# The graph stage's first relu as a DVE maximum with a constant, its bias product removed, in a new instruction order

### What is the reference?

```python
def _L2_gnn_ref(x, adj, Wg0, bg0, Wg1, bg1, Wih, Whh, bih, bhh):
    h = jax.nn.relu(jnp.einsum('ts,bsh->bth', adj, x @ Wg0 + bg0))
    h = jax.nn.relu(jnp.einsum('ts,bsh->bth', adj, h @ Wg1 + bg1))
    ...
    for p in range(1, MAX_SKIP + 1):
        nw = Tv // p
        wins = h[:, :nw * p, :].reshape(Bv * nw, p, Hd)
        last = _lstm_last(Wih[p - 1], Whh[p - 1], bih[p - 1], bhh[p - 1], wins)
        idx = jnp.arange(nw) * p + (p - 1)
        h = h.at[:, idx, :].set(last.reshape(Bv, nw, Hd))
    return h
```

### What does the change do?

The bias product of `w0` goes. It had put the bias B (feature by node) into the bank before the relu. As relu(a + B) = max(a, -B) + B, `y0` becomes a maximum with the constant -B, now on DVE, and the B left over is carried through the next weight: y1's addend becomes bg1 + B times Wg1, where it was bg1. Both constants are made once: PE's `brs` gives B, DVE's `nbrs` -B, PE's `brsW` (-B) times Wg1, DVE's `y1c` the sum. They use chain 0's bankB between its steps z3 and w0. All engines get a new `PLAN`; of it the steps of `gcn` and a few others are shown.

```diff
-        "pe": ["warm1", "warm0", "colsum"],
+        "pe": ["warm1", "warm0", "colsum", "brs", "brsW"],
...
-    "gcn": {"pe": ["q", "w0", "w1", "w2"], "act": ["qH", "y0", "hin"], "dve": ["qL", "y1", "hinL"]},
+    "gcn": {"pe": ["q", "w0", "w1", "w2"], "act": ["qH", "hin"], "dve": ["qL", "y0", "y1", "hinL"]},
...
+            "warm1": (1556,), "warm0": (5872,), "colsum": (8528,), "brs": (30402,), "brsW": (36623,),
...
-            "q": (37985, 41834, 49414, 59498), "w0": (42738, 43670, 53263, 62005), "w1": (44602, 46031, 57196, 64335),
-            "w2": (54894, 47985, 60402, 67000),
+            "q": (37985, 42533, 52995, 58298), "w0": (41834, 44451, 55297, 60805), "w1": (43547, 46288, 57394, 63601),
+            "w2": (52091, 48242, 59901, 65567),
...
-            "h2": (34599, 39581, 46615, 57388),
+            "h2": (34540, 39577, 51172, 56355),
...
-            "qH": (39088, 42937, 50517, 60601), "y0": (43942, 44803, 55664, 63240),
-            "hin": (56154, 49998, 61659, 68103),
+            "qH": (39088, 43636, 54098, 59401), "hin": (53194, 49345, 61004, 67455),
...
+        nbrs, y1c = sb("nbrs", [P]), sb("y1c", [P])
...
+        brs_bank = bankB[0]
...
+                if step == "nbrs":
+                    dve.wait_ge(*after_const("pe", "brs"))
+                    v.tensor_scalar(nbrs[:, :], brs_bank[:, 0:P], -1.0, None, ALU.mult).then_inc(done, 1)
+                if step == "y1c":
+                    dve.wait_ge(loaded["rows_bc"], 16)
+                    dve.wait_ge(*after_const("pe", "brsW"))
+                    v.scalar_tensor_tensor(out=y1c[:, :], in0=brs_bank[:, P:2 * P], scalar=-1.0, in1=rows_bc[:, 2, :],
+                                           op0=ALU.mult, op1=ALU.add).then_inc(done, 1)
...
+                if step == "y0":
+
+                    dve.wait_ge(*after_const("dve", "nbrs"))
+                    dve.wait_ge(*after("gcn", "pe", c, "w0"))
+                    v.tensor_tensor(y0[c], as_b(bankB[c]), over_b(nbrs[:, :]), ALU.max).then_inc(done, 1)
                 if step == "y1":
-                    dve.wait_ge(loaded["rows_bc"], 16)
+                    dve.wait_ge(*after_const("dve", "y1c"))
                     dve.wait_ge(*after("gcn", "pe", c, "w1"))
-                    v.tensor_tensor(y1[c], as_b(bankA[c]), over_b(rows_bc[:, 2, :]), ALU.add).then_inc(done, 1)
+                    v.tensor_tensor(y1[c], as_b(bankA[c]), over_b(y1c[:, :]), ALU.add).then_inc(done, 1)
...
-                if step == "y0":
-                    act.wait_ge(*after("gcn", "pe", c, "w0"))
-                    a(flat(y0[c]), bankB[c][:, :], ACT.Relu).then_inc(done, 1)
...
+                if step == "brs":
+                    pe.wait_ge(*after_const("dve", "rsL", "bgL"))
+                    pe.wait_ge(*after("front", "act", 0, "z3"))
+                    mm_(brs_bank[:, 0:P], bg_r[0:96, :], rs_r[0:96, :], start=True, stop=True).then_inc(done, 1)
+                if step == "brsW":
+                    pe.wait_ge(loaded["mats"], 16)
+                    pe.wait_ge(*after_const("dve", "nbrs"))
+                    mm_(brs_bank[:, P:2 * P], nbrs[:, :], Wg1, start=True, stop=True).then_inc(done, 1)
...
                 if step == "w0":
-                    pe.wait_ge(*after_const("dve", "rsL", "bgL"))
-                    mm_(as_b(bankB[c]), bg_r[0:96, :], over_b(rs_r[0:96, :]), start=True, stop=False)
+                    if c == 0:
+                        pe.wait_ge(*after_const("dve", "y1c"))
                     pe.wait_ge(*after_const("pool", "Wg0L"))
                     pe.wait_ge(*after("gcn", "act", c, "qH"))
-                    mm_(bankB[c][:, :], Wg0H[:, :], flat(qH[c]), start=False, stop=False)
+                    mm_(bankB[c][:, :], Wg0H[:, :], flat(qH[c]), start=True, stop=False)
...
                 if step == "w1":
-                    pe.wait_ge(*after("gcn", "act", c, "y0"))
+                    pe.wait_ge(*after("gcn", "dve", c, "y0"))
```

More of the change, by code:

```diff
@@ L72 @@
     "const": {
-        "pe": ["warm1", "warm0", "colsum"],
+        "pe": ["warm1", "warm0", "colsum", "brs", "brsW"],
         "act": ["fh0", "semH", "Wg0H", "W2H", "W1H"],
         "dve": ["half", "warm", "identr", "fst", "fag", "fve", "ebH", "in0", "ebL", "colsum", "rsL", "in1", "a_in",
-                "out0", "out1", "a_out", "biasH", "biasL", "W3H", "bgH", "bgL", "gb", "gbO", "gbIF", "W4H", "w1",
+                "out0", "out1", "a_out", "biasH", "biasL", "W3H", "bgH", "bgL", "nbrs", "y1c", "gb", "gbO", "gbIF", "W4H", "w1",
                 "w2", "maskr", "w2r", "w1r"],
@@ L107 @@
         "const": {
-            "warm1": (1556,), "warm0": (5872,), "colsum": (8528,),
+            "warm1": (1556,), "warm0": (5872,), "colsum": (8528,), "brs": (30402,), "brsW": (36623,),
         },
         "front": {
[L111 to L116, removed]
+            "outb": (8754, 12007, 16003, 19999), "inb": (9220, 12473, 16469, 20465),
+            "hT": (9725, 12939, 16935, 20931), "in": (10247, 14243, 17375, 21371),
+            "gates": (11111, 15107, 19103, 25511), "out": (13379, 18239, 22235, 31764),
+            "z0": (23099, 29352, 35573, 45238), "z1": (23624, 29877, 36098, 45763),
+            "z2": (24461, 30714, 36935, 47192), "z3": (24986, 31239, 37460, 47717),
+            "sem": (26407, 32628, 38889, 49146),
         },
         "gcn": {
-            "q": (37985, 41834, 49414, 59498), "w0": (42738, 43670, 53263, 62005), "w1": (44602, 46031, 57196, 64335),
-            "w2": (54894, 47985, 60402, 67000),
+            "q": (37985, 42533, 52995, 58298), "w0": (41834, 44451, 55297, 60805), "w1": (43547, 46288, 57394, 63601),
+            "w2": (52091, 48242, 59901, 65567),
         },
         "lstm": {
[5 rows of a table removed]
[5 rows of a table added]
         },
         "pair": {
-            "3.0xig": (84131, 91418), "3.0xfo": (85941, 92348), "3.1xig": (87286, 96945), "3.1xfo": (88216, 97875),
-            "3.1rig": (89146, 98805), "3.1rfo": (90282, 99941), "3.2xig": (92813, 101155), "3.2xfo": (93743, 103453),
-            "3.2rig": (94673, 104383), "3.2rfo": (95809, 105519),
+            "3.0xig": (83397, 90684), "3.0xfo": (86087, 92544), "3.1xig": (86552, 96211), "3.1xfo": (87482, 97141),
+            "3.1rig": (88412, 98071), "3.1rfo": (89548, 99207), "3.2xig": (91614, 100421), "3.2xfo": (93009, 102059),
+            "3.2rig": (93939, 103649), "3.2rfo": (95075, 104785),
         },
         "last": {
[5 rows of a table removed]
[5 rows of a table added]
         },
         "att": {
[5 rows of a table removed]
[5 rows of a table added]
         },
@@ L150 @@
         "const": {
-            "fh0": (801,), "semH": (16595,), "Wg0H": (33896,), "W2H": (37207,), "W1H": (38569,),
+            "fh0": (808,), "semH": (9174,), "Wg0H": (37207,), "W2H": (44125,), "W1H": (44641,),
         },
         "front": {
[6 rows of a table removed]
[6 rows of a table added]
         },
         "gcn": {
-            "qH": (39088, 42937, 50517, 60601), "y0": (43942, 44803, 55664, 63240),
-            "hin": (56154, 49998, 61659, 68103),
+            "qH": (39088, 43636, 54098, 59401), "hin": (53194, 49345, 61004, 67455),
         },
         "lstm": {
[7 rows of a table removed]
[7 rows of a table added]
         },
         "pair": {
[4 rows of a table removed]
[4 rows of a table added]
         },
         "last": {
[10 rows of a table removed]
[10 rows of a table added]
         },
         "att": {
[5 rows of a table removed]
[5 rows of a table added]
         },
@@ L201 @@
         "const": {
[L202 to L207, removed]
+            "half": (876,), "warm": (877,), "identr": (1614,), "fst": (3325,), "fag": (3822,), "fve": (4078,),
+            "ebH": (6362,), "in0": (6568,), "ebL": (6822,), "colsum": (8953,), "rsL": (9291,), "in1": (9492,),
+            "a_in": (9816,), "out0": (10014,), "out1": (10897,), "a_out": (11658,), "biasH": (22371,),
+            "biasL": (23585,), "W3H": (23787,), "bgH": (25302,), "bgL": (28123,), "nbrs": (35286,), "y1c": (38005,),
+            "gb": (38957,), "gbO": (50579,), "gbIF": (50663,), "W4H": (50741,), "w1": (93907,), "w2": (99775,),
+            "maskr": (102350,), "w2r": (105643,), "w1r": (105833,),
         },
         "front": {
[7 rows of a table removed]
[7 rows of a table added]
         },
         "gcn": {
-            "qL": (39718, 43567, 51147, 61231), "y1": (45773, 47202, 58591, 65506),
-            "hinL": (56784, 51744, 62289, 68733),
+            "qL": (39718, 44266, 54797, 60031), "y0": (42802, 45507, 56265, 62295),
+            "y1": (46714, 47459, 58565, 64772), "hinL": (55394, 49975, 61691, 68089),
         },
         "lstm": {
[6 rows of a table removed]
[6 rows of a table added]
         },
         "pair": {
-            "3.0c": (86254, 94326), "3.0h": (88059, 96946), "3.1ig": (91877, 101708), "3.1fc": (92297, 102128),
-            "3.1c": (92838, 102669), "3.1h": (93906, 103727), "3.2ig": (97378, 106712), "3.2fc": (97799, 107427),
```

(17 more changed lines are left out.)

### What does the profiler show before the change?

The page is one execution under the profiler, slowest core; times in us unless marked ns, Lnnn a source line. Parts: engine busy times, 40 slices in busy tenths (PEclk is TensorE's granted clock), DMA queues, the critical chain, the costliest instruction groups (busy, mean ns, idle before and its releaser), DMA issues.

```text
span 155.2 us, 2893 instructions; the slowest of 8 cores (153.2 to 155.2 us)
## 1 busy us (share of the span) xinstructions
PE 145.5 (94%) x937; PEld 123.2 (79%) x937; DVE 125.2 (81%) x430; ACT 119.7 (77%) x321; POOL 29.5 (19%) x54
## 2 busy tenths in 40 slices
PE   5996999999999999999999999999999999889990
PEld 2464656969989998898999989878999998677770
DVE  3757999999965268797879898488898899999892
ACT  3273899889996529899996767565979889999970
POOL 2640643033457009000000000000000031413000
PEclk9999999999999999999999999999999999999999
DMA  3858920000000000000000000000000000000216
GB/s 97 221 110 215 282 84 0 0 2 0 6 0 0 0 4 2 0 0 0 0 4 0 0 2 0 4 0 0 2 0 4 0 0 0 4 0 2 68 39 170
DMA packets 7184, 5.13 MB, mean 33 GB/s; under 512 B 768, under 2 KB 6144, under 8 KB 7168
## 3 DMA queue, kind: packets, MB, share of 16 engines
q1 hardware_dynamic: 7168, 4.94, 11.9%
HBM read 3.89 MB, written 1.05 MB: 32 GB/s over the span
## 4 chain that ended last, share of the span: by engine, by line
PE 60%; DVE 15%; ACT 14%; DMA 4%; SPq 3%; issue 1%; DVEq 0%; ACTq 0%
PE bank L1097 14%; PE bank L1091 9%; PE bank L1083 8%; PE bank L1085 8%; ACT h L840 5%; DMA xin<-in_x 4%; PE bank L1050 3%; PE bank L1039 3%; DVE st L563 2%; PE bank L1077 2%; PE bank L1072 2%; PE bank L1058 2%; ACT u L874 2%; SPq L461 2%; PE bank L977 2%; ACT z L901 2%
## 5 line engine op out<-in xcount | busy, mean ns | idle before, releaser
L901 ACT ACTIVATE z<-bank,gb 128x128 f32<-128x128 f32 (+3 forms) x102 | 42.8, 463 | 11.3 <-PE bank L1097 5.7
L1097 PE MATMUL bank<-e,WhhT 128*128 128x128 f32 (+2 forms) x160 | 30.2, 331 | 0.5 <-DVE e L768 0.5
L492 POOL TENSOR_TENSOR rs<-ve,half 128x4 f32<-128x4 f32 (+1 forms) x17 | 17.2, 1014 | 50.6 <-DVE ve L574 50.6
L1097 PEld LDWEIGHTS bank<-e,WhhT 128*128 128x128 f32 x160 | 23.6, 190 | 3.7 <-DVE e L768 0.9
L1083 PE MATMUL bank<-hH,WihH 128*128 128x256 f32 (+2 forms) x72 | 21.8, 321 | 0.0
L1085 PE MATMUL bank<-hH,WihL 128*128 128x256 f32 (+2 forms) x72 | 20.5, 299 | 0.0
L840 ACT ACTIVATE h<-x,nb,rs 128x128 f32<-128x128 f32 x48 | 19.7, 487 | 0.2
L1091 PE MATMUL bank<-hL,WihH 128*128 128x256 f32 (+2 forms) x72 | 17.2, 302 | 0.0
L1083 PEld LDWEIGHTS bank<-hH,WihH 128*128 128x128 f32 x72 | 13.6, 189 | 0.6 <-ACT z L901 0.2
L1085 PEld LDWEIGHTS bank<-hH,WihL 128*128 128x128 f32 x72 | 13.6, 189 | 0.4
L1091 PEld LDWEIGHTS bank<-hL,WihH 128*128 128x128 f32 x72 | 11.6, 188 | 0.7 <-DVE hL L785 0.2
(11 more groups left out here) (141 smaller groups left out, 338.5 us busy)
## 6 DMA issues: line engine op xcount, KB each, us to landing
xin<-in_x SPq DMA_DIRECT2D x8, 128.0 KB, 3.8
WihT<-in_wih_t SPq DMA_DIRECT2D x1, 1024.0 KB, 13.7
out<-xin SPq DMA_DIRECT2D x8, 128.0 KB, 2.0
WhhT<-in_whh_t SPq DMA_DIRECT2D x1, 768.0 KB, 12.6
rows_bc<-in_rows SPq DMA_DIRECT2D x1, 320.0 KB, 9.4
mats<-in_sem_gcn_w SPq DMA_DIRECT2D x1, 320.0 KB, 10.1
graph_t<-in_graph SPq DMA_DIRECT2D x1, 256.0 KB, 3.8
attW<-in_att_w SPq DMA_DIRECT2D x1, 64.0 KB, 10.3
```

The lines of the kernel that those rows point to most:

```text
L492: return g.tensor_tensor(rs[c][:, of], ve[c][:, 0, of], half[:, of], ALU.pow)
L901: return a(dst, src, ACT.Tanh, bias=gb[:, p - 1, which:which + 1], scale=(1.0 if which == G else 0.5) * (1.0 if p == 1 else 0.5))
L1097: ins = mm_(dst, weights[:, which * P:(which + 1) * P], x_, start=False, stop=True, skip_group_check=True)
```

### How long did it take before?

| | before |
|---|---|
| time, median of 3 runs | 156.4 us (156.28 to 156.71) |
| time of the profiled execution | 156.96 us |
| its span, slowest core (6) | 155.2 us |
| spans of all cores | 153.2 to 155.2 us |
| PE busy | 145.5 us (94%) |
| DVE busy | 125.2 us (81%) |
| ACT busy | 119.7 us (77%) |
| POOL busy | 29.5 us (19%) |

### What was expected?

TensorE was taken to bound the kernel where the change acts: 0.96 us removed less 0.24 us added is about 0.7 us, of which 0.6 us arrives: 156.4 - 0.6 = 155.8 us, range 154.9 to 156.9 us.

### Faster or slower?

New time over old: 0.9922, so faster.

The changed kernel takes 155.31 us (155.27 to 155.41, 4 runs), the kernel before in the same series 156.56 us (156.28 to 156.83): ratio 0.9922, with an interval of 0.9901 to 0.9942, or 1.25 us less. The profiled execution took 155.30 us. Times are medians; a run is left out where the cores of one die were granted less of TensorE's clock than the others and took over 1% longer, or where it lay over 1.5% above the fastest of its kernel.

What follows compares the result with a forecast made beforehand.

Steps and rivals of the forecast that it cites:

- What a removed product saves: Graph stage on PE: four bias products of 512 columns removed, each adding 0.24 us to the chain of waits, 0.96 us.
- What the two small products cost: Two added PE products of 128 columns for the constants: 0.12 us for one, at most that for the other, 0.24 us.
- What reaches the end: Tail, 130 to 140 us: ACT and DVE set the pace, so of about 0.7 us gained 0.6 us was expected to arrive.
- The move of the relu: Graph stage, ACT to DVE: the link w0 to w1 grows by only 0.09 us, which other chains' products can fill.
- The new order: Many steps shift in the tail too, in either direction; allowed about 0.6 us each way.
- The strongest way to the other side: Graph stage: DVE delivers late, PE stands about 0.4 us in each of four chains; loss of 0.9 us, 157.3 us.

### Why was the prediction right, and where its sum was not?

**The main cause** of the 1.25 us is that four bias products of 512 columns left a TensorE that sets the pace for some 80 us. With these products alone put back in the changed kernel, the stretch from the first bias product of the semantic layer to the last recurrent product (27 to 133 us into the run, here and below on core 4) went from 105.49 to 106.34 us (106.44 us before), and the kernel to 155.91 us, where the changed one takes 155.31 us. The second cause is at the start of the new order: a change of it alone gave 0.54 us.

**The forecast as a whole.** It was 155.8 us, 0.6 us faster; measured is 155.31 us, 1.25 us faster than before, inside the range of 154.9 to 156.9 us. The direction and the mechanism of the removed products held; the size was half of what came. The rest is a cost that was not there, a discount that was not due, and a gain at the start. The last was covered by the allowance of the range and not foreseen, which is luck and not insight.

**What a removed product saves.** The sum took 0.24 us for each, the distance from one product to the next, and not the 0.44 us that each lasts: 0.96 us. Putting the four back gave 0.85 us. This step held. The Trainium skill has the reason in "TensorE: Matmul & The Clock Gate", section "Step-by-step: what each phase is for": the drain of one matmul overlaps the fill of the next, and for 512 columns it states about 216 ns from one to the next. The traces agree in kind, with 0.23 to 0.24 us.

**What the two small products cost: a step that failed.** The sum charged 0.24 us for the two products of 128 columns that make the constants, at the price of a product in a row of products. They cost nothing: with both left out the stretch was 105.50 us against 105.49. They were put where TensorE stood waiting 0.23 and 0.26 us for ScalarE to empty a bank in the old order; in the new one the distance between the neighbours is 0.49 us without the product and 0.48 us with it. The forecast had seen that PE has no idle time from 42 us on, and used that price at 31 and 37 us, where it had some.

**What reaches the end: a discount that was not due.** The forecast held back a part of the gain, since ScalarE and VectorE fill the tail. The whole 0.95 us was still there at the last recurrent product, 133 us into the run, and behind it nothing was lost: from there to the end of a core's span it took 20.2 to 20.7 us before and 20.2 to 20.9 us after. On the slowest core of each profile the span went from 155.2 to 153.5 us, 0.62 us of it ahead of the stretch, 0.86 us in it and 0.2 us behind it. A likely reading, argued and not tried: what fills ScalarE and VectorE in the tail is work that TensorE hands them, so they start it earlier too.

**The move of the relu: rightly priced at nothing.** The forecast counted 0.09 us more for the relu on VectorE, which other chains' products would fill. With the new order and the bias products kept, the stretch was 106.61 us with the relu on ScalarE and 106.34 us with it on VectorE. So the 0.95 us are made up of 0.17 us lost by the order alone, 0.27 us gained by the move and 0.85 us by the products.

**The new order: allowed for, but not read.** The forecast gave it 0.6 us either way. Two things came of it.
- At the start it gains, on cores with a late load. Before, VectorE took statistics that need the last load of x ahead of a gate step that chain 0 was waiting for; on the slowest core it stood 2.27 us for that load and TensorE 1.31 us in consequence. The kernel before with those statistics alone moved behind the gate step ran in 156.32 us instead of 156.86 us, 0.54 us less (ratio 0.9963, 0.9943 to 0.9983), with the later stretch unchanged. The Trainium skill has it as a rule, in "DMA: Bandwidth & Descriptors", section "Rules for kernel authors": issue a DMA early and wait for its semaphore late. The traces agree, with 2.27 us on one core, and nothing on a core whose load was in time.
- In the graph stage it gains nothing by itself (the old arithmetic in the new order: 106.61 us of stretch against 106.44) but the new arithmetic pays in it. In the old order, with the relu in the places that it had on ScalarE, the new arithmetic ran in 158.66 us, 1.3% slower than before, with 107.85 us of stretch; 0.43 us of that loss came ahead of the graph stage, in part by a constant step that was moved forward. Whether another placement in the old order would pay is not known.

**The sum by the runs.** 0.95 us of the stretch and 0.54 us of the start are 1.5 us, against 1.25 us measured, of which the interval leaves 0.9 to 1.55 us. The start's share probably depends on how late the loads are: the kernel before ranged from 156.28 to 156.83 us over the four runs beside the changed one, and from 155.67 to 157.77 us over all, the changed one from 155.27 to 155.41 us over its four.

**The strongest way to the other side** was that VectorE, with 2.8 us more work, delivers late and TensorE stands 0.4 us in each chain. It is real: in the old order TensorE waited for the moved relu and for a qL that came late in VectorE's list, and the kernel was slower. In the new order a wait of 0.21 us for chain 0's relu was found, as below.

### What carries over to other kernels?

Here, work taken from an engine that hardly waits came back nearly in full, at the distance between its instructions and not at their duration; work added to it was free where it fitted into one of its waits, so a price needs the place too. Moving an operation to another engine can't be judged apart from that engine's order: the same arithmetic was 0.8% faster in one order and 1.3% slower in the other. On a kernel timed by its slowest core, look in every core's start for an in-order engine that waits for a late load ahead of work that is ready.

### What was not expected of the hardware?

**A "busy" TensorE can hide waits.** The stretch from 42 to 48 us reads 6.00 of 6.00 us busy after the change, with no idle time in any row. Yet on core 4 eight products with adj take 0.81 us at one place and 1.02 us at the next:

```profile
38.95 1.05 PE L1080 MATMUL bank<-graph_t,h 128*128 128x128 f32 x8
39.76 0.48 PE L1068 MATMUL bank<-bias_r,share_r 128*128 128x512 f32 x1
...
43.45 1.05 PE L1080 MATMUL bank<-graph_t,h 128*128 128x128 f32 x8
44.47 1.16 PE L1094 MATMUL bank<-mats,z 128*128 128x128 f32 x8
```

```profile
43.72 0.69 DVE L740 TENSOR_TENSOR z<-bank,nbrs 128x512 f32<-128x512 f32 x1 [2.36 <-PE bank L1090]
```

The relu ends at 43.72 + 0.69 = 44.41 us, and w1, the product of its result with Wg1, starts at 44.47 us: TensorE waited 0.21 us for it, covered by the modelled ends of the matmuls before. Starts show such waits, busy time doesn't. "Perfetto Trace Analysis" of the Trainium skill, section "Identifying the Most-Contended Engine", says that matmul busy time is no good measure of how close a kernel is to its limit, because matmuls are pipelined; this trace agrees that it misleads, with 6.00 of 6.00 us busy over a wait of 0.21 us.

**The compute part repeats far better than the run.** The stretch from the first semantic bias product to the last recurrent product agrees within 0.08 us over the eight cores of the changed kernel, while the cores' spans differ by 1.5 us. For effects of half a per cent, a distance between two landmarks in the trace says more than the time of some runs.
